# Running ranks of a graph layer's edge sort in two PSUM banks, opened from a row tile built on GpSimd

## What was changed

The step `rank_start` and the four products that opened a unit's bank are gone. Even steps of a unit accumulate in one bank, odd steps in the other. Steps 0 and 1 each open their bank with one product of a matrix of ones by a row tile `startrow` (98 x 392), which GpSimd builds for each unit from `gsb` and a smaller `starts8`, up to four units ahead. A later step adds `after` times the one-hot tile of two steps back, `ones16` (all ones) times that of one step back, and `own` times its own. So rank j waits for the reduction of step j-2, and the signal that two one-hot tiles are free comes in steps 3, 5 and 7. The message rows of a unit are two steps, one for each block. The VectorE step list is as before. Two semaphores that chained instructions become one, and so do two for loads of `x`.

```diff
-        starts8 = esb("starts8", [NBLK, NS, NBLK, NS], BF16)
+        starts8 = esb("starts8", [NBLK, NBLK, NS], BF16)
+        ones98 = esb("ones98", [NBLK, P], BF16)
+        ones16 = esb("ones16", [P, P], F16)
...
+        startrow = sb("startrow", [NBLK, 2, NBLK, NS], BF16)
...
+        AHEAD = 4
...
             def _(pool):
                 link = Chain(pool, b_plchain)
+                def start_row(q, par):
+
+                    later(pool, b_startfree, 2 * q - 2)
+                    pool.tensor_tensor(startrow[:, par, :, :].rearrange("b m (t k) -> b m t k", k=2),
+                                       starts8[:, :, :].rearrange("b m (t k) -> b m t k", k=2),
+                                       gsb[:, :].rearrange("b (t q k) -> b t q k", t=2, k=2)[:, :, bass.ds(q, 1), :]
+                                       .rearrange("b t o k -> b (t o) k").unsqueeze(1).to_broadcast([NBLK, NBLK, 2, 2]),
+                                       ALU.mult).then_inc(b_start, 1)
+
+                for q in range(2):
+                    start_row(q, q % 2)
...
-                scatter(0, 0)
-                with pool.Fori(0, (NQ - 1) // 2) as pair:
+                for q in range(2, AHEAD):
+                    start_row(q, q % 2)
+                with pool.Fori(0, (NQ - AHEAD) // 2) as pair:
                     for k in range(2):
-                        scatter(2 * pair + (1 + k), (1 + k) % 2)
+                        start_row(2 * pair + (AHEAD + k), (AHEAD + k) % 2)
+                        scatter(2 * pair + k, k)
...
-                def rank_start(q, par):
-
-                    later(pe, b_rank, 8 * q - 8)
-                    for s in range(NS):
-                        nc.tensor.matmul(pr[:, par, 0:RW], gsb[:, bass.ds(column(q, s), 1)].to_broadcast([NBLK, P]),
-                                         starts8[:, s, :, :].rearrange("b m s -> b (m s)"), start=(s == 0), stop=False,
-                                         skip_group_check=True)
-
-                def own_rank(j):
+                def rank(j):
+
+
+
+                    e = j % 2
+
                     def step(q, par):
-                        pe.wait_ge(b_oh, 4 * q + j // 2 + 1)
-                        nc.tensor.matmul(pr[:, par, 0:RW], own[:, :], ohb[:, j, :, :], start=False,
-                                         stop=False, skip_group_check=True).then_inc(b_r, 1)
-                    return step
-
-                def rest_rank(j):
-                    def step(q, par):
-
-                        pe.wait_ge(b_rank, NJ * q + j + 1)
-                        last = nc.tensor.matmul(pr[:, par, 0:RW], after[:, :], ohb[:, j, :, :], start=False,
-                                                stop=False, skip_group_check=True)
-                        if j % 2:
+                        bank = pr[:, e, 0:RW]
+                        if j < 2:
+                            pe.wait_ge(b_start, q + 1)
+                            later(pe, b_rank, NJ * q - 1 + e)
+                            last = nc.tensor.matmul(bank, ones98[:, :], startrow[:, par, :, :].rearrange("b m s -> b (m s)"),
+                                                    start=True, stop=False, skip_group_check=True)
+                            last.then_inc(b_startfree, 1)
+                        else:
+                            pe.wait_ge(b_rank, NJ * q + j - 1)
+                            last = nc.tensor.matmul(bank, after[:, :], ohb[:, j - 2, :, :], start=False, stop=False,
+                                                    skip_group_check=True)
+                        if j > 0:
+                            last = nc.tensor.matmul(bank, ones16[:, :], ohb[:, j - 1, :, :], start=False, stop=False,
+                                                    skip_group_check=True)
+                        if j > 2 and j % 2:
                             last.then_inc(b_ohfree, 1)
+                        if j % 2 == 0:
+                            pe.wait_ge(b_oh, 4 * q + j // 2 + 1)
+                        nc.tensor.matmul(bank, own[:, :], ohb[:, j, :, :], start=False, stop=False,
+                                         skip_group_check=True).then_inc(b_r, 1)
                     return step
...
-                def y_rows(q, par):
-                    pe.wait_ge(b_xnt, q + 1)
-                    pe.wait_ge(b_small, 2)
-                    later(pe, b_yc, q)
-                    for k in range(2):
+                def y_rows(k):
+                    def step(q, par):
+                        if k == 0:
+                            pe.wait_ge(b_xnt, q + 1)
+                            pe.wait_ge(b_small, 2)
+                            later(pe, b_yc, q)
                         for c in range(KC):
...
-                steps = [(2.9, fold), (15.7, rank_start), (2 * WID + 0.9, clear_perm), (2 * WID + 8.9, destinations)]
-                steps += [(WID + 2 * j, own_rank(j)) for j in range(NJ)]
-                steps += [(WID + 2 * j + 1.6, rest_rank(j)) for j in range(NJ - 1)]
+                steps = [(2.9, fold), (2 * WID + 0.9, clear_perm), (2 * WID + 8.9, destinations)]
+                steps += [(WID + 2 * j, rank(j)) for j in range(NJ)]
                 steps += [(2 * WID + 4 * m + 2.8, permute(m)) for m in range(4)]
-                steps += [(7.2, transpose_xn), (9.8, y_rows)]
+                steps += [(7.2, transpose_xn), (9.8, y_rows(0)), (11.8, y_rows(1))]
...
-                            nc.vector.tensor_reduce(raw[:, par, j, :], pr[:, par, 0:RW].rearrange("p (b s) -> p s b", s=NS),
+                            nc.vector.tensor_reduce(raw[:, par, j, :], pr[:, j % 2, 0:RW].rearrange("p (b s) -> p s b", s=NS),
```

More of the change, by code:

```diff
@@ L60, with __init__ @@
 class Chain:
-    def __init__(self, engine, sem):
-        self.engine, self.sem, self.n = engine, sem, 0
+    def __init__(self, engine, sem, n=0):
+        self.engine, self.sem, self.n = engine, sem, n
     def __call__(self, instruction):
@@ L220, in gps_layer @@
         a_poolc = sem("a_poolc")
-        a_chain = sem("a_chain")
+        v_chain = sem("v_chain")
+        linked = []
         a_keys = sem("a_keys")
@@ L235, in gps_layer @@
         NPOOLC = 8
-        NPOOL = 25
+        NPOOL = 27
         zall = NTX * P * 2
@@ L312, in _ @@
                 pool.memset(maskl[:, :], 1.0).then_inc(a_poolc, 1)
-                pool.memset(starts8[:, :, :, :], 0.0).then_inc(a_poolc, 1)
+                pool.memset(starts8[:, :, :], 0.0).then_inc(a_poolc, 1)
                 pool.memset(beforef[:, :], 1.0).then_inc(a_poolc, 1)
                 pool.memset(oneb[:, :], 1.0).then_inc(a_pool, 1)
+                pool.memset(ones98[:, :], 1.0).then_inc(a_pool, 1)
+                pool.memset(ones16[:, :], 1.0).then_inc(a_pool, 1)
                 pool.memset(onef[:, :], 1.0).then_inc(a_pool, 1)
@@ L339, in _ @@
                 select(beforef[:, :], ALU.is_ge, 0.0, -1, [[1, P]], -1, a_pool)
-                select(starts8[:, :, :, :], ALU.not_equal, float(GS), 0, [[1000, NS], [-1, NBLK], [-1000, NS]], 1, a_pool)
+                select(starts8[:, :, :], ALU.not_equal, float(GS), 0, [[-1, NBLK], [0, NS]], 1, a_pool)
                 select(own[:, :], ALU.is_ge, 0.0, -1, [[1, P]], -1, a_poolc)
@@ L428, in _ @@
             def _(dve):
-                link = Chain(dve, a_chain)
+                link = Chain(dve, v_chain)
                 nc.vector.memset(srci[:, EFULL:ECOL], NBLK * P)
@@ L501, in _ @@
                 dve.wait_ge(a_sums, 5)
+                linked.append(link.n)
         phase.close()
@@ L547, in gps_layer @@
         b_w = sem("b_w")
-        b_xl = sem("b_xl")
-        b_chain = sem("b_chain")
         b_small = sem("b_small")
@@ L555, in gps_layer @@
         b_ohfree = sem("b_ohfree")
+        b_start = sem("b_start")
+        b_startfree = sem("b_startfree")
         b_r = sem("b_r")
@@ L611, in stores @@
                                  ).then_inc(b_yst, 16)
-                load_x(sp, XA, NXL).then_inc(b_xl, 16)
+                load_x(sp, XA, NXL).then_inc(a_x, 16)
                 with sp.Fori(0, NQ) as q:
@@ L648, in scatter @@
                                     in_offset=None).then_inc(b_scat[t], 16)
-                scatter(0, 0)
-                with pool.Fori(0, (NQ - 1) // 2) as pair:
+                for q in range(2, AHEAD):
+                    start_row(q, q % 2)
+                with pool.Fori(0, (NQ - AHEAD) // 2) as pair:
                     for k in range(2):
-                        scatter(2 * pair + (1 + k), (1 + k) % 2)
+                        start_row(2 * pair + (AHEAD + k), (AHEAD + k) % 2)
+                        scatter(2 * pair + k, k)
+                if (NQ - AHEAD) % 2:
+                    start_row(NQ - 1, (NQ - 1) % 2)
+                    scatter(NQ - 1 - AHEAD, (NQ - 1 - AHEAD) % 2)
+                for q in range(NQ - AHEAD, NQ):
+                    scatter(q, q % 2)
                 for t in range(2):
@@ L803, in y_rows @@
```

(18 more changed lines are left out.)

## The computation

```python
xn = layernorm(x)
gathered = edge_weight[:, None] * xn[dst]
e1 = segment_sum(gathered, src, num_segments=12500)
e2 = e1 * (learnable_diag + 1.0)
gnn = (xn - e2) @ weight + bias
x = x + gnn + mix(xn)
x = x + ffn(layernorm(x))
```

## The kernel as it stood

| | |
|---|---|
| median of 3 runs | 3806.44 us |
| lowest, highest | 3801.04, 3810.08 us |
| the profiled execution's own time | 3814.85 us |
| its span in the trace | 3813.2 us |
| mean granted TensorE clock of the span | 0.844 |
| busy: TensorE, VectorE, GpSimd | 3078.8, 1929.2, 2204.7 us |
| `DVE raw<-pr` reductions (line 854) | x392, 219.3 us busy, 205.2 us idle before them, put down to `PE pr` (line 745) |
| `PE pr<-ohb,after` (line 753) | x343, 161.1 us busy, 149.4 us idle before them, put down to `DVE raw` (line 854) |
| `PE pr<-ohb,own` (line 745) | x392, 188.4 us busy |

### Its profile

The page is one execution under the profiler, slowest core; times in us unless marked ns, Lnnn a source line. Parts: engine busy times, 40 slices in busy tenths (PEclk is TensorE's granted clock), DMA queues, the critical chain, the costliest instruction groups (busy, mean ns, idle before and its releaser), DMA issues. The chain is left out here.

```text
span 3813.2 us, 56818 instructions
## 1 busy us (share of the span) xinstructions
PE 3078.8 (81%) x12821; PEld 1964.0 (52%) x12821; DVE 1929.2 (51%) x5197; ACT 935.7 (25%) x3785; POOL 2204.7 (58%) x2335
## 2 busy tenths in 40 slices
PE   7667776777775888888888888888888888887698
PEld 3343444444443555555555565655655655664476
DVE  9566666666664555555555444444444444443221
ACT  2222122122121222222222133333333333333000
POOL 5233344334335777777777777777777777773022
PEclk8655556556556999999999899999999999998799
DMA  4100000000002444444444444444444444442254
GB/s 156 54 28 28 31 28 28 31 31 28 28 31 84 121 120 119 119 121 118 120 119 119 118 131 128 129 123 127 128 125 126 130 124 128 131 122 66 84 183 158
DMA packets 206046, 373.87 MB, mean 98 GB/s; under 512 B 46363, under 2 KB 119416, under 8 KB 206004
## 3 DMA queue, kind: packets, MB, share of 16 engines
q0 software_dynamic: 101920, 247.37, 23.9%
q1 hardware_dynamic: 101922, 124.14, 10.1%
q10 hardware_dynamic: 2162, 1.87, 0.2%
HBM read 303.96 MB, written 69.24 MB: 98 GB/s over the span
## 5 line engine op out<-in xcount | busy, mean ns | idle before, releaser
L1222 POOL DMA_INDIRECT X<-message_rows,idxs x1764 | 1682.6, 954 | 610.4 <-issue 586.2
L1463 DVE TENSOR_SCALAR ohw<-ion,place_c,weight_c 128x128 f32<-128x128 f32 x1782 | 632.8, 364 | 1084.1 <-PE pacc L1326 1053.4
L1326 PE MATMUL pacc<-X,ohw 128*128 128x256 f32 x3528 | 948.9, 388 | 88.1 <-DMA X<-message_rows,idxs 64.3
L1326 PEld LDWEIGHTS pacc<-X,ohw 128*128 128x128 f32 x3528 | 639.7, 193 | 413.3 <-issue 234.5
L644 POOL DMA_INDIRECT sorted_edges<-recs,pos x392 | 390.6, 996 | 602.9 <-DVE recs L904 492.3
L1344 PE MATMUL pS<-wkv,xt 128*128 128x512 f32 x784 | 373.9, 599 | 28.1 <-DVE both_ L1515 28.1
L854 DVE TENSOR_REDUCE raw<-pr 128x4 int32<-128x392 f32 x392 | 219.3, 559 | 205.2 <-PE pr L745 205.0
L1419 PE MATMUL pS<-ya,shared 128*128 128x256 f32 x784 | 244.7, 442 | 85.2 <-DVE shared L1584 85.2
L769 PE MATMUL pperm<-val,place 128*128 128x96 bf16 x1568 | 174.7, 270 | 137.3 <-DVE val L889 137.2
L753 PE MATMUL pr<-ohb,after 128*128 128x392 f16 x343 | 161.1, 470 | 149.4 <-DVE raw L854 149.4
L1288 ACT ACTIVATE shared<-pl,nmx 128x64 f32<-128x64 f32 x784 | 234.2, 338 | 182.0 <-DVE nmx L1571 181.7
(11 more groups left out here) (290 smaller groups left out, 3918.7 us busy)
## 6 DMA issues: line engine op xcount, KB each, us to landing
X<-message_rows,idxs POOLq DMA_INDIRECT x1764, 2.8
xt<-xn_transposed SPq DMA_DIRECT2D x196, 128.0 KB, 2.4
slice_weights_t<-shared SPq DMA_DIRECT2D x98, 256.0 KB, 2.4
st<-slice_weights_t SPq DMA_DIRECT2D x98, 256.0 KB, 2.6
xn_transposed<-xnt SPq DMA_DIRECT2D x49, 256.0 KB, 2.3
message_rows<-ybb SPq DMA_DIRECT2D x49, 256.0 KB, 2.1
out_x<-ob POOLq DMA_DIRECT2D x97, 128.0 KB, 2.0
big<-in_x SPq DMA_DIRECT2D x8, 1280.0 KB
```

The source lines that it names most:

```text
L1222: pool.indirect_dma_start(out=X[:, u, :], out_offset=None, in_=y_d, in_offset=bass.IndirectOffsetOnAxis(ap=idxs[:, u:u + 1], axis=0)).then ...
L1326: nc.tensor.matmul(pacc[:, r, 0:D], ohw[:, u, :], X[:, u, :], start=(u == 0), stop=(u == RT - 1)).then_inc(c_xfree[u], 1)
L1463: nc.vector.tensor_scalar(ohw[:, u, :], ion[:, :], place_c[:, bass.ds(t, 1)], weight_c[:, bass.ds(t, 1)], ALU.is_equal, ALU.mult).then_inc ...
```

## Forecast, written ahead of the run

It took the edge-sorting stage to be bound by two in-order engines passing work to and fro, neither full. Added gap time less saved reduction waits gave about +3.3 us a unit, times 49: +160 us, so 3965 us, range 3860 to 4050.

## Measured

The kernel now needs 4.3% more time.

The changed kernel takes 3975.85 us (3971.51 to 3977.32, 4 runs) against 3806.52 us before in the same comparison: ratio 1.0434, 95% interval [1.0401, 1.0467], so slower by 169 us.

The account below looks back on a forecast made before the run.

Parts of the forecast that it names:

- third gap: Edge sorting, third pair of one-hots to next unit's first: 8.09 us at full clock, five more products at half price, +0.8 us.
- first gap: Edge sorting, first to second pair of one-hots: 4.84 us, five more products, destinations and half the message rows, 3.7 us more.
- saved reduction wait: VectorE in edge sorting: waits less at each reduction, as rank j waits for reduction j-2; 1.5 to 2 us saved inside gaps.
- second gap: Edge sorting, second to third pair of one-hots: 5.79 us, half the message rows exchanged for products, about +0.5 to 1 us.
- deduction for saved waits: Edge-sorting gaps: 1.5 to 2 us of reduction waits set against the added time, leaving net about +3.3 us a unit.
- GpSimd has room: GpSimd in edge sorting: busy 372 of 960 us, so it has room for a row tile.
- unit's length: Edge-sorting stage: 372 message products at 8 a unit, about 46 units of 20.7 us.
- rival of a full clock: Edge sorting: denser products lift granted clock from 0.59 towards full, products and message rows cost half, about 3770 us; faster 0.13.

## Afterwards

### Why the prediction was right

A unit is one round of eight steps over the edges, and 49 of them make up the edge-sorting stage. VectorE builds one-hot tiles in pairs; a gap, below, is the time from the start of one pair to the start of the next, and the third gap runs to the next unit's first pair. Gaps of the kernel before and of the changed kernel are means over 45 units.

- **The cause was forecast, and the runs show it.** The changed kernel is slower, 3975.9 for 3806.5 us, because a pair of one-hot tiles comes free only with the products of step 3, 5 and 7, while VectorE still asks for it earlier in its list and holds the places and values of the next permutation behind that request. Its wait before the one-hots went from 103 to 450 us. With the first three pairs placed later in VectorE's list and nothing else changed, that wait is zero and the kernel takes 3657.5 us, 4.0% under the kernel before. Part of this gain is the granted clock, 0.78 instead of 0.64 in the stage; no run separates the two.
- **More work by itself is not the cause.** The four more products a unit and the row tile on GpSimd are all in that kernel of 3657.5 us.
- **What stands ahead of the signal is paid.** The prediction counted products of 0.33 us into each gap. With the signal that a pair is free moved one product forward the kernel took 3928.7 us, 47 us less, against 33 to 49 us by that count.
- **The first gap was sized too large.** The prediction put 3.7 us more there; the trace has 2.7 us (4.83 to 7.51 us). It counted five more products ahead of the signal. There are four more, since the `own` product of the step stands behind the signal, and two of the five in all ran at the full clock, 0.17 us apart, in the unit shown. Half the message rows took 1.4 us there, from 603.09 us to the next product at 604.52 us, not 1.8. No saved reduction wait stood against it, since in the kernel before VectorE waited for no reduction in this gap.
- **The second gap was sized too large as well.** The prediction put 0.5 to 1 us more there, ahead of its deduction for saved waits; the trace has 0.1 us less (6.54 to 6.41 us), at a granted clock of 0.73 where the kernel before had 0.54. By the timeline, 3.2 us a unit of waiting before reductions went out of this gap, and 3.3 us of waiting before the one-hots came in. With both halves of the message rows moved into this gap it took 7.52 us, the first 6.33 us, and the kernel the same 3975 us.
- **The third gap came out right for another reason.** The prediction put 0.8 us for five more products; the trace has 1.1 us (8.88 to 9.96 us). By the timeline four more stand between the permutation and the signal, and with the row tile built on ScalarE the gap took 9.26 us, only 0.4 us more than before. The other 0.7 us are a cost that the prediction missed: the row tile's product on GpSimd starts up to 0.24 us ahead of VectorE's slot comparison, which then takes 1.05 instead of 0.43 us. "GpSimd has room" was true of its time and said nothing of what its product would run against. The Trainium skill, page "SBUF — State Buffer", section "SBUF: two separate sides", says that GpSimd and VectorE share a pair of ports as an exclusive lock, which a VectorE instruction with two inputs in SBUF needs as well against a GpSimd instruction that reads SBUF; whichever starts first holds it for the whole instruction. Both instructions here have two inputs in SBUF. The trace agrees: the comparison ended 0.27 to 0.29 us after the GpSimd product, whether it had started 0.04 or 0.24 us after its start. With the row tile on ScalarE the comparison took 0.43 us again, but the kernel took 3956.9 us, 19 us less and not 33: in about half of the units read, products of the first gap that had run at the full clock ran at the low one, and that gap grew by 0.5 us in the mean.
- **The saved reduction waits were real, but not 1.5 to 2 us of path.** Idle time before the reductions fell from 205 to 7 us, 4.0 us a unit, none of it in the first gap. VectorE stood before the one-hots instead, 9.2 us a unit where it had been 2.1.
- **That the sum came so close is in part luck.** The gaps add up to 3.6 us more a unit; the prediction had 3.3. It had 1.0 us too much in the first gap. In the other two it had about 0.4 us less than before, with its deduction for saved waits, where the trace has 0.95 us more, 0.7 us of it the collision that it didn't foresee. The cause and the direction don't rest on this luck; that 3965 us came within 11 us of 3976 does.
- **The unit's length was misread, without harm.** The prediction divided 960 us by 372 message products at 8 a unit and got 20.7 us, but the 372 were counted over 940 us (200 to 1140 us), which gives 20.2. The trace has 20.26 us a unit over the first 46. The forecast multiplied by 49 units and didn't use the length. The one unit from which it took its gaps was shorter than most, 18.7 us.
- **The rival of a full clock did not come.** The granted clock of the stretch rose only from 0.59 to 0.64. It was 0.78 in the kernel with the later one-hots, where the wait before them was gone.

### What to carry to other kernels

A deeper dependence between two engines that issue in order (here step j on the reduction of step j-2) is only worth what the rest of the ring allows: list every signal that the change makes later, and look at where the other engine asks for it in its own order. Here the same two banks cost 169 us with the request left in its place and, with it moved behind the step that frees the buffer, gained 51 us over the old scheme with the same move. In the kernel before, the move alone was worth 101 us, near the 103 us of idle time before the one-hots. In the changed kernel the same move took away 450 us of such idle time and gained 318 us, as 140 us of waiting came back before the reductions: idle time before one group bounds what can come back, and doesn't promise it.

### What was not expected of the hardware

- A two-input product of 98 x 392 on GpSimd (0.96 us mean) stretched a 128 x 512 comparison on VectorE from 425 to 1046 ns in the median. In the 45 units where one such product overlaps it, the comparison started 0.04 to 0.24 us after the product and ended 0.27 to 0.29 us after the product's end, wherever it had started. In no unit did the comparison start first, so what that order would cost is not shown.
- The granted clock is not spread evenly over a unit: 0.57, 0.73 and 0.64 in the three gaps of the changed kernel, 0.50, 0.54 and 0.68 in the kernel before. Taking 0.6 us of wait out of one gap was followed by a first gap that ran at 0.50 in 7 of 15 units and at 0.60 to 0.77 in the others, so that a gap whose steps no edit had touched changed by 0.5 us in the mean. Sums over a unit followed the forecasts better than single gaps did.
